# Ring of four tiles for the query weights of an attention layer, and one order for all steps

## What was changed

The query weights get four tiles of 4 x 512 columns, which take turns: for an even group the high parts lie in tile 0, the low parts in 1; for an odd group in 3 and 2, the low parts being written over the raw ones. The raw output weights use the tile that is free. Key and value weights have three tiles of their own. The next group's query weights are loaded at step 0, split by ScalarE at the ends of steps 2 to 5 and by VectorE at the ends of steps 3 to 6. Key and value weights are loaded at step 1 and split in two halves, one by VectorE at the end of step 6, one by GpSimd in step 7. The output weights are loaded at step 7 instead of 2. All engines run step 7 in the common order. In the prologue the split follows the same tiles.

```diff
+        ring = [sb(f"ring{i}", [P, KT, QW], F32R) for i in range(4)]     # ring_in: the same memory as F32
+        wkv_raw = sb("wkv_raw", [P, KT, 2 * D])
+        def wq_hi(g):
+            return ring[0 if g % 2 == 0 else 3]
+        def wq_lo(g):
+            return ring[1 if g % 2 == 0 else 2]
+        def wq_raw(g):
+            return ring_in[2] if g == 0 or g % 2 else ring_in[1]
+        def wo_raw(g):
+            return ring_in[3 if g % 2 == 0 else 0]
...
# SyncE (loads)
                 if g < HK - 1 and b == 0:
-                    sp.wait_ge(wqkv_lo_pool, (g + 1) * HALF_K)
-                    sp.wait_ge(wqkv_lo_dve, (g + 1) * HALF_K)
-                    sp.dma_start(wqkv_raw[:], wqkv[g + 1]).then_inc(wqkv_in, 16)
-                if g < HK - 1 and b == 2:
-                    sp.wait_ge(wo_lo_pool, (g + 1) * HALF_O)
-                    sp.wait_ge(wo_lo_dve, (g + 1) * HALF_O)
-                    sp.dma_start(wo_raw[:], wo[g + 1]).then_inc(wo_in, 16)
+                    load_wq(g + 1)
+                if g < HK - 1 and b == 1:
+                    sp.wait_ge(wkv_lo_pool, g + 1)
+                    sp.wait_ge(wkv_lo_dve, g + 1)
+                    load_wkv(g + 1)
+                if g < HK - 1 and b == B - 1:
+                    sp.wait_ge(projq_done, (g + 1) * B)
+                    load_wo(g + 1)
                 turn_pages(s + 3)
...
# TensorE
-                    if bn == 0:
-                        pe.wait_ge(o_lo, s)
-                        project_out()
-                    elif project_next:
-                        project_q(bn, None)
+                    project_q(bn, g if bn else g + 1)
                     scores(s, b, 2)
                     scores(s, b, 3)
-                    if bn == 0 and project_next:
-                        project_q(bn, g + 1)
-                    if project_next:
-                        project_kv(bn)
-                    if bn == 0:
-                        pass
-                    elif finish_before:
+                    project_kv(bn, g if bn else g + 1)
+                    if finish_before:
...
# ScalarE
-                    if bn == 0 and project_next:
-                        split_wqkv(g + 1, (2, 3))
+                    if bn == 0:
+                        split_wkv(g + 1, 1)
                     exp(s, b, 0)
...
-                    if project_next and bn:
-                        copy_q(s + 1)
+                    copy_q(s + 1)
                     exp(s, b, 2)
                     exp(s, b, 3)
-                    if project_next and bn == 0:
-                        copy_q(s + 1)
...
-                    if b == B - 2 and not last:
-                        split_wqkv(g + 1, (0,))
                     split_p(s, 4)
...
+                    if 2 <= b < 2 + KT and not last:
+                        split_wq(g + 1, (b - 2,))
                     if b == B - 2 and not last:
-                        split_wqkv(g + 1, (1,))
+                        split_wkv(g + 1, 0)
...
# VectorE
-                    if bn == 0:
-                        split_o(s - 1)
                     maximum(s, b, 0)
-                    if finish_before and bn:
+                    if finish_before:
                         split_o(s - 1)
...
-                    if bn == 0:
-                        if project_next:
-                            split_wqkv(g + 1, (1,))
-                        inverse(s, 1)
-                        maximum(s, b, 2)
-                        maximum(s, b, 3)
-                        inverse(s, 2)
-                        inverse(s, 3)
-                        if project_next:
-                            rope_q2(s + 1, bn)
-                    else:
-                        maximum(s, b, 2)
-                        maximum(s, b, 3)
-                        inverse(s, 1)
-                        rope_q2(s + 1, bn)
-                        inverse(s, 2)
-                        inverse(s, 3)
+                    maximum(s, b, 2)
+                    maximum(s, b, 3)
+                    inverse(s, 1)
+                    rope_q2(s + 1, bn)
+                    inverse(s, 2)
+                    inverse(s, 3)
...
+                    if 3 <= b < 3 + KT and not last:
+                        split_wq(g + 1, b - 3)
                     if b == B - 2 and not last:
-                        split_wqkv(g + 1, (0,))
+                        split_wkv(g + 1)
...
# GpSimd
-                    if b == B - 1 and not last:
-                        split_wqkv(g + 1, (1,))
+                    if b == B - 1:
+                        split_wkv(g + 1)
...
-                    if bn:
-                        rope_q1(s + 1, bn)
+                    rope_q1(s + 1, bn)
                     normalise(s, 1)
                     normalise(s, 2)
-                    if bn == 0 and project_next:
-                        rope_q1(s + 1, bn)
...
-                    if b == B - 2 and not last:
-                        split_wqkv(g + 1, (0,))
```

More of the change, by code:

```diff
@@ L52 @@
 WARM = 14
-WQKV_POOL, WQKV_DVE = (0, 2), (1, 3)
+WQ_POOL_0, WQ_DVE_0 = (0, 2), (1, 3)
 WO_POOL, WO_DVE = (0, 3), (1, 2)
@@ L104, in cond_resid_kernel @@
         minus_half = sb("minus_half", [P, 1 + REP])
[L107 to L110, removed]
+        with ExitStack() as names:
+            ring_in = [names.enter_context(nc.sbuf_tensor(f"ring_in{i}", [P, KT, QW], F32)) for i in range(4)]
+        ring = [sb(f"ring{i}", [P, KT, QW], F32R) for i in range(4)]
+        wkv_raw = sb("wkv_raw", [P, KT, 2 * D])
+        wkv_hi = sb("wkv_hi", [P, KT, 2 * D], F32R)
+        wkv_lo = sb("wkv_lo", [P, KT, 2 * D], F32R)
         wo_hi = sb("wo_hi", [P, REP, HID], F32R)
         wo_lo = sb("wo_lo", [P, REP, HID], F32R)
+        def wq_hi(g):
[6 more added lines that the diff above has]
+            return ring_in[3 if g % 2 == 0 else 0]
         kv_raw = sb("kv_raw", [P, 2, CT, 2 * D])
@@ L155, in cond_resid_kernel @@
         b_b = [b_all[slot * PSIZE:slot * PSIZE + R + 1] for slot in range(NB)]
-        lw, lw_hi, lw_lo = wo_raw, wo_hi, wo_lo
+        lw, lw_hi, lw_lo = ring_in[3], wo_hi, wo_lo
         xT_hi, xT_lo = ([t[:, slot].rearrange("p (t n) -> p t n", t=KT) for slot in range(PT_SLOTS)] for t in (pT_hi, pT_lo))
@@ L168, in cond_resid_kernel @@
         places += [kv_raw[:, 1, 2 * i:2 * i + 2].rearrange("p t n -> p (t n)") for i in range(2)]
-        places += [flat[:, 0:HID], wqkv_raw[:, 0, 0:HID]]
+        places += [flat[:, 0:HID], ring_in[2][:, 0]]
         xT_b = [place.rearrange("p (t n) -> p t n", t=KT) for place in places]
@@ L174, in cond_resid_kernel @@
         key_t = flat[:, B * HALF:B * HALF + L]
-        key_pos = wo_raw[:, 0]
+        key_pos = ring_in[3][:, 0]
         squares_0 = [rot2[:, h * D:(h + 1) * D] for h in range(1 + REP)]
@@ L180, in cond_resid_kernel @@
         PAIR = 2 * P
[L181 to L186, removed]
+        spare = [t[:, :, :].rearrange("p k n -> p (k n)") for t in ring]
+        last_p = [[t[:, 0:NT * PAIR].rearrange("p (t n) -> p t n", t=NT) for t in spare[2 * i:2 * i + 2]] for i in range(2)]
+        last_o = [[t[:, NT * PAIR:(NT + 1) * PAIR] for t in spare[2 * i:2 * i + 2]] for i in range(2)]
         last_bank = [[ps_r[:, PROJ_Q], ps_r[:, PROJ_KV], ps_s[:, 0]], [ps_s[:, 1], ps_s[:, 2], ps_s[:, 3]]]
@@ L203, in cond_resid_kernel @@
         b_in = [sem(f"b_in{slot}") for slot in range(NB)]
-        wqkv_in = sem("wqkv_in")
+        wq_in = sem("wq_in")
+        wkv_in = sem("wkv_in")
         wo_in = sem("wo_in")
@@ L235, in cond_resid_kernel @@
         x1lo_ready = sem("x1lo_ready")
-        wqkv_hi_ready = sem("wqkv_hi_ready")
-        wqkv_lo_pool = sem("wqkv_lo_pool")
-        wqkv_lo_dve = sem("wqkv_lo_dve")
+        wq_hi_ready = sem("wq_hi_ready")
+        wq_lo_pool = sem("wq_lo_pool")
+        wq_lo_dve = sem("wq_lo_dve")
+        wkv_hi_ready = sem("wkv_hi_ready")
+        wkv_lo_pool = sem("wkv_lo_pool")
+        wkv_lo_dve = sem("wkv_lo_dve")
         wo_hi_ready = sem("wo_hi_ready")
@@ L305, in arrived, with wq_dve_count @@
             return 16 * (s // 2 + 1)
+        def wq_dve_count(g, k):
+            return HALF_K + (g - 1) * KT + k + 1
         def split3(pe, o, w_hi, w_lo, m_hi, m_lo, first, last):
@@ L314, in _, with load_wq, load_wkv, load_wo @@
         def _(sp):
+            def load_wq(g):
+                sp.dma_start(wq_raw(g)[:], wqkv[g][:, :, 0:QW]).then_inc(wq_in, 16)
+            def load_wkv(g):
+                sp.dma_start(wkv_raw[:], wqkv[g][:, :, QW:WCOLS]).then_inc(wkv_in, 16)
+            def load_wo(g):
+                sp.dma_start(wo_raw(g)[:], wo[g]).then_inc(wo_in, 16)
             def store_pages(s):
@@ L345, in _ @@
                 sp.dma_start(xT_b[b], xT[b]).then_inc(xT_in[b], 16)
-            sp.dma_start(wqkv_raw[:], wqkv[0]).then_inc(wqkv_in, 16)
+            load_wq(0)
+            load_wkv(0)
             sp.wait_ge(a_in, 16 * B)
@@ L356, in _ @@
             load_blocks(0)
-            sp.wait_ge(wqkv_lo_pool, HALF_K)
```

(78 more changed lines are left out.)

## The computation

```python
x = x + (x @ W + b + (x @ A[adapter]) @ Bm[adapter] * 2)      # x: 8 x 128 x 512
q, k, v = x @ Wq.T, x @ Wk.T, x @ Wv.T                        # 32, 8, 8 heads of 128
q = rope(rmsnorm(q, q_norm_w), pos)
k = rope(rmsnorm(k, k_norm_w), pos)
k_all = concat([k_cache[block_table], k])                     # 512 cached + 128 new keys
v_all = concat([v_cache[block_table], v])
scores = where(valid, q @ k_all.T * SCALE, -1e30)
x = x + softmax(scores) @ v_all @ Wo.T
```

## Where the time went without the edit

| | |
|---|---|
| median of 3 runs | 1157.25 us (1156.42 to 1157.66) |
| profiled execution, its span | 1156.68 us, 1154.6 us |
| TensorE matmul busy | 1129.3 us (98%) |
| VectorE busy | 891.6 us (77%) |
| ScalarE busy | 803.5 us (70%) |
| GpSimd busy | 826.5 us (72%) |
| TensorE on the chain that ended last | 80% |
| VectorE, ScalarE, GpSimd on that chain | 9%, 4%, 4% |
| granted TensorE clock, mean | 0.997 |

### One profiled run, no edit

How to read it: one execution, slowest core, us unless ns; L and a number is a source line. 1 busy time by engine, 2 the same in 40 slices (tenths; PEclk the granted TensorE clock), 3 DMA queues, 4 the chain that set the end, 5 groups by cost and what they waited for, 6 DMA issues and landing times.

```text
span 1154.6 us, 19963 instructions
## 1 busy us (share of the span) xinstructions
PE 1129.3 (98%) x6663; PEld 991.2 (86%) x6663; DVE 891.6 (77%) x2105; ACT 803.5 (70%) x2082; POOL 826.5 (72%) x1093
## 2 busy tenths in 40 slices
PE   8899999999999999999999999999999999999998
PEld 6578888888888888888888888888888888888887
DVE  7687777877787778777788777887778877787776
ACT  4367767766767767776677676786677767777665
POOL 6867767866777677776687667777677766876753
PEclk9999999999999999999999999999999999999999
DMA  7544321441333432442234333144224323223310
GB/s 246 128 130 108 74 63 48 129 101 46 74 72 93 111 74 47 119 110 63 48 74 118 85 74 74 37 128 110 60 52 114 81 81 74 64 47 73 74 56 28
DMA packets 185806, 97.77 MB, mean 85 GB/s; under 512 B 138340, under 2 KB 171620, under 8 KB 183656
## 3 DMA queue, kind: packets, MB, share of 16 engines
q1 hardware_dynamic: 175832, 62.15, 22.3%
q0 software_dynamic: 9728, 34.08, 10.1%
q10 hardware_dynamic: 144, 0.26, 0.1%
HBM read 77.60 MB, written 18.87 MB: 84 GB/s over the span
## 4 chain that ended last, share of the span: by engine, by line
PE 80%; DVE 9%; ACT 4%; POOL 4%; DMA 1%; issue 1%; SPq 0%; DVEq 0%; POOLq 0%
PE ps_r L308 11%; PE ps_r L309 11%; PE ps_r L310 11%; PE ps_s L523 10%; PE ps_o L308 6%; PE ps_s L308 6%; PE ps_s L309 6%; PE ps_s L310 6%; PE ps_o L310 6%; PE ps_o L309 6%; PE ps_r L444 2%; DVE prob L945 2%; ACT prob L682 1%; POOL rs L1108 1%; POOL wqkv_lo L1147 1%; ACT pT_hi L695 1%
## 5 line engine op out<-in xcount | busy, mean ns | idle before, releaser
L682 ACT ACTIVATE prob<-prob,neg_max,rs 128x640 f32<-128x640 f32 x256 | 236.5, 924 | 145.8 <-DVE neg_max L951 145.8
L945 DVE CUSTOM_DVE_ANT_0 prob<-ps_s,mask 128x640 f32<-128x640 f32 x256 | 209.1, 817 | 120.7 <-PE ps_s L310 118.1
L1102 POOL TENSOR_SCALAR prob<-prob,inv_sum 128x640 f32<-128x640 f32 x191 | 211.8, 1115 | 64.1 <-DVE inv_sum L956 62.4
L811 DVE TENSOR_TENSOR pT_lo<-ps_s,pT_hi 128x512 fp32r<-128x512 f32 x252 | 161.6, 683 | 21.9 <-ACT pT_hi L695 21.2
L309 PE MATMUL ps_r<-wqkv_lo,x1T_hi 128*128 128x512 f32 (+1 forms) x512 | 173.4, 339 | 0.0
L308 PE MATMUL ps_r<-wqkv_hi,x1T_hi 128*128 128x512 f32 (+1 forms) x512 | 173.3, 338 | 0.0
L310 PE MATMUL ps_r<-wqkv_hi,x1T_lo 128*128 128x512 f32 (+1 forms) x512 | 173.1, 338 | 0.0
L695 ACT ACTIVATE pT_hi<-ps_s 128x512 fp32r<-128x512 f32 x252 | 137.1, 600 | 44.8 <-PE ps_s L523 44.7
L523 PEld LDWEIGHTS ps_s<-eye,prob 128*128 128x128 f32 x1260 | 144.8, 140 | 21.2 <-ACT prob L687 4.3
L523 PE MATMUL ps_s<-eye,prob 128*128 128x128 f32 x1260 | 159.9, 273 | 2.8 <-ACT prob L687 2.7
L308 PE MATMUL ps_s<-kT_hi,qT_hi 128*128 128x320 f32 x512 | 158.9, 310 | 0.6 <-DVE row_max L945 0.3
(11 more groups left out here) (202 smaller groups left out, 2856.4 us busy)
## 6 DMA issues: line engine op xcount, KB each, us to landing
k_bounce<-kv_raw SPq DMA_DIRECT2D x64, 256.0 KB, 2.6
k_blocks<-k_bounce SPq DMA_DIRECT2D x256, 64.0 KB, 4.2
wqkv_raw<-wqkv SPq DMA_DIRECT2D x8, 1536.0 KB, 8.2
wo_raw<-wo SPq DMA_DIRECT2D x8, 1024.0 KB, 6.4
out<-acc SPq DMA_DIRECT2D x7, 256.0 KB, 2.6
wo_raw<-WT SPq DMA_DIRECT2D x4, 256.0 KB, 4.4
acc<-x SPq DMA_DIRECT2D x1, 1024.0 KB, 5.4
kv_raw<-kv,idx POOLq DMA_INDIRECT x64, 4.9
```

Source lines behind the costliest of these rows:

```text
L682: nc.scalar.activation(prob[:, h], prob[:, h], ACT.Exp, scale=rs[:, b % 2, h:h + 1], bias=neg_max[:, h:h + 1], accum_out=row_sum[:, h:h + ...
L811: return v.tensor_tensor(dst, whole, hi.bitcast(F32), ALU.subtract)
L945: v.tensor_tensor_reduce(out=prob[:, h].rearrange("p (a n) -> p a n", a=2), in0=ps_s[:, 2 * (h % 2):2 * (h % 2) + 2, 0:NH], in1=mask[:, b] ...
L1102: q.tensor_scalar(prob[:, h], prob[:, h], inv_sum[:, h:h + 1], 1.0, ALU.mult, ALU.mult).then_inc(prob_pool, 1)
```

## Measured

New time over old: 0.9865, so faster.

The kernel after takes 1141.58 us (median of 4 runs, 1139.8 to 1141.77) against 1156.84 us for the kernel before in the same series: ratio 0.9865, 95% interval 0.9853 to 0.9878, 15.3 us faster. The forecast was 1142.2 us.

The account below looks back on a forecast made before the run. TensorE was taken to set the pace, short of work only in each group's last step. Seven boundaries times 2.23 us gave 15.6 us, less 0.5 us leftovers: 1157.25 - 15.1 = 1142.1 us; predicted 1142.2 us, range 1140.5 to 1145.5.

Parts of the forecast that it names:

- TensorE sets the pace: Where the change acts: ordinary steps last 16.74 us with TensorE busy throughout; only each group's last step, 18.97 us, differs.
- 7 x 2.23 = 15.6 us: Last step of each group: 18.97 - 16.74 = 2.23 us to be saved at each of seven boundaries, 15.6 us.
- 0.5 us would be left over at the boundaries: Eighth step: 0.5 us of the 15.6 us allowed for small leftovers, since a little work still sits there.
- the waits at the boundaries: TensorE was said to wait at the query's transposes in eight places, 9.5 us, of which 5.4 us in the prologue.
- GpSimd's low part ahead of its inverse root: Last step: a 1.86 us low part delays the inverse root, so VectorE's first maximum starts 1.0 us after its scores.
- the late projection and a mid-step low part: Last step: the projection and a 0.95 us VectorE low part hold up maxima, rotation and the query's transposes.
- the added VectorE chunks: Step ends: four chunks of about 0.64 us lift VectorE work from 12.64 to about 13.3 us, off the path.
- GpSimd's piece: Eighth step: 512-column GpSimd work of about 1.25 us, less than the 1.86 us that leaves it.
- the loads in neighbouring steps: Two 1 MB loads hold back key blocks on their queue; boundaries cost some 3 us, about 1163 us; slower 0.02.

## Afterwards

### Why the prediction was right, and what it had wrong

The time was right: 1142.2 us forecast, 1141.6 us measured; 15.1 us were to be saved, and 15.3 us were. The main cause is that step 7, the last step of each group, which projects with the next group's weights, no longer runs in an order of its own with splits in it: it lasted 18.97 us and now lasts 16.74 us, exactly the length at which TensorE has work all the time, at seven boundaries. The larger part of it is the order: with the old order put back and everything else of the change kept, the kernel took 1152.0 us and the step 18.25 us. The rest is the low parts made just before and in that step: with those left out of the old kernel it took 1152.4 us and the step 18.24 us. With the old order kept on the other engines but taken off TensorE, the new kernel took 1147.2 us and the step 17.60 us. So by step lengths, taken off one after another, the 2.23 us are 0.72 us for the low parts, 0.65 us for the late query projection on TensorE, and 0.86 us for the old order of the other engines, which copy and rotate the query late. What the low parts alone would cost in the common order, no run shows.

Point by point:

- That TensorE sets the pace, that ordinary steps last 16.74 us and only the last step of a group more, so that 7 x 2.23 = 15.6 us can be saved: right. This part of the sum needed no cause, only the lengths of an ordinary step and of the last one, and it carried the forecast.
- That 0.5 us would be left over at the boundaries: wrong. Nothing is left; step 7 shows 16.74 us with 13.89 us on VectorE and 13.24 us on GpSimd. That the profiled execution still matched is partly luck: in it the same transposes behind the prologue began 1.28 us later than before (160.36 against 159.08 us), mainly because TensorE ran some 3 us of the prologue at the lower clock. The change doesn't make the prologue longer: with more VectorE work added to the new kernel that stretch was missing, the window of step 7 began at 179.46 us instead of 180.41 (179.29 before), and the profiled execution took 1140.8 us instead of 1141.7.
- That the waits at the boundaries are those for the query's transposes: this was read from one kind of wait of three. It comes eight times in the old kernel, 9.5 us in all, but only seven of these, 4.1 us, are at the boundaries; the eighth is in the prologue. At each boundary TensorE also waited 0.38 us for the last scaled probabilities and 0.54 us for the low parts of the probabilities, which the forecast didn't see.
- That GpSimd's low part ahead of its inverse root delays VectorE's first row maximum by 1.0 us, and the step with it: this step of the reasoning failed. In the trace the maximum started 0.84 us after the last matmul of its scores. With that low part moved behind the inverse root and nothing else changed, the old kernel became slower, 1162.1 us: the first maximum came only 0.4 us earlier, as VectorE's own low part and the split of the last output stood ahead of it, and VectorE's low part in mid-step grew from 0.95 to 2.59 us because it now fell into GpSimd's. Nor is that 1.0 us a measure of what can be gained there: with all low parts of these weights left out, the first maximum still came only 0.45 us earlier than before, while the third, behind the mid-step low parts, came 1.4 us earlier. After the change the first maximum starts 1.19 us behind the start of the scores, once they are there, and with GpSimd's root ready 0.7 us sooner it started at the same 1.19 us.
- That the late projection and a mid-step low part hold up the maxima, the rotation and the transposes: right in kind, but it was half a sentence where it should have been the main point. Two thirds of the gain, 1.51 of 2.23 us, are what putting the old order back costs.
- That the added VectorE chunks, 0.64 us each, are not on the path: right, at 0.68 us each. With five more such chunks per group, 24 us of VectorE work in all, the kernel stayed at 1141.1 us. GpSimd's piece took 1.30 us against 1.25 estimated. With GpSimd making the query chunks instead of VectorE the kernel took 1142.2 us, so that VectorE makes them is no part of the gain.
- That the loads in neighbouring steps might hold back the key blocks, named as the strongest way to a slower kernel: did not happen. Blocks took 4.2 us to land before and after, and the step with the load of the query weights lasts 16.74 us.

VectorE and GpSimd hold each other up in the old step 7. In the kernel before, the second rotation product of the query lasted 1.50 us where GpSimd's 1.51 us product overlapped it, and ended 0.3 us after that; after the change the two no longer overlap and it takes 0.42 us. The low part of the cached keys fell from 1.27 to 0.67 us; before, it ended 0.55 us after a low part of GpSimd that it had run into. It goes the other way too: GpSimd's inverse root took 1.82 us beside VectorE's low parts, and 1.03 us in an ordinary step. The Trainium skill, page "SBUF — State Buffer", section "Who interferes with whom", says that a VectorE instruction with two SBUF inputs contends with a GpSimd instruction that reads SBUF, that the port pair which they share is an exclusive lock, and that issue order decides who blocks. The trace agrees. With GpSimd's low part moved behind the root, GpSimd made two in a row: VectorE's low part of the keys had started just ahead of the second and took 0.71 us, and the second took 2.28 us where the first took 1.87; VectorE's next low part started within that one, took 2.59 us instead of 0.95, and ended 0.82 us after it.

### What to carry to other kernels

Measure the length of a step in which the bounding engine never waits and compare each odd step with it: the difference times its count is the most that mending it can give, whatever its cause; here all of it was gained. Give the next block's operands tiles of their own so that they are ready a step early and every step can keep the order that works; shifting one piece of preparation within the odd step made it worse here (1162.1 us against 1157.7), as its neighbours and the other engine's accesses decide what it costs. Put preparation at the end of a step, where here up to 15.4 us of VectorE work in 16.7 us cost nothing.

### What the runs showed of the hardware

A wait costs more than the gap that the trace shows. The gaps of step 7 before add to 1.51 us and the step lost 2.23 us; the other 0.72 us counted as busy. TensorE's busy time fell by 2.6 us in total while the span fell by 14.7 us. The Trainium skill, page "Perfetto Trace Analysis", section "Identifying the Most-Contended Engine", calls the busy share of matmuls a bad measure of nearness to the limit because they are pipelined. The trace agrees: with the same matmuls the busy time of the first group's step 7 fell from 17.45 to 16.74 us.

The granted clock of TensorE fell early in the prologue of the profiled execution after, and not at that place before. Windows of the kernel after:

```profile
15.00:17.00 2.00, 1.79 (x7) 1.48 (x8) 1.93 (x5) 1.04 (x2) 1.70 (x2) 0.88 0.45 154
17.00:18.00 1.00, 1.00 (x4) 0.81 (x3) 0.93 (x3) 1.00 (x3) 0.70 (x2) 0.50 0.02 6
```

And of the kernel before:

```profile
17.00:18.00 1.00, 1.00 (x6) 0.77 (x6) 0.97 (x2) 1.00 (x3) 0.74 (x1) 1.00 0.11 33
```

In both TensorE stood idle for about 2 us first (2.11 us after, 1.88 us before). After, the clock then went to 0.50, the 1.2 GHz level, until about 20 us, and matmuls of 512 columns followed each other every 0.43 us instead of 0.23; seven of them cost some 1.4 us. The length of this wait does not decide it. Of the eight kernels traced for this case, four show the drop, with waits of 1.86, 2.07, 2.11 and 2.24 us, and four do not, with 1.85, 1.88, 1.90 and 2.04 us. The shortest of the first group is the old kernel with GpSimd's low part later, the longest of the second the new kernel with the old order. What does decide it is open. The four timed runs of the kernel after had mean clocks of 0.995 to 0.997, and the one at 0.997 was the quickest, 1139.8 us.

A second stretch at 0.50 is common to both kernels and so costs the change nothing that shows: TensorE waited 5.4 us before and 5.3 us after at the end of the prologue, and the clock stood at 0.50 from 56 to 62 us before and from 58 to 64 us after.
